# State-space stage: squares of three channel blocks added on GpSimd, one product of one column in place of three

## The chip, the core and the metric

The kernel runs on one core of a Trainium2 chip. A core has five engines that run their own instruction streams and meet at semaphores: TensorE (PE, matrix products into the PSUM banks), VectorE (DVE), ScalarE (ACT), GpSimd (POOL) and SyncE (SP, which here issues DMAs). The metric is the device time of one execution in microseconds (us), lower is better.

## What is computed

The reference is a small language-model tower: embedding, a test-time-training layer, a mixture of experts, a state-space (Mamba-2) layer and a tree-shaped feed-forward layer, over 128 batches of 128 tokens with 192 features. The change touches the end of the state-space layer alone:

```
y = jnp.moveaxis(ys, 0, 1) + x * D[None, None, :, None]
y = y.reshape(b, l, D_INNER)
y = y * jax.nn.silu(z)
y = y * jax.lax.rsqrt(jnp.mean(y * y, axis=-1, keepdims=True) + EPS) * norm_w
return jnp.einsum('bld,ed->ble', y, out_proj_w)
...
h = h + sigmoid(gate1) * out
```

D_INNER is 384, so `y` of one batch is held as three channel blocks of 128 partitions by 128 tokens. The mean of `y * y` runs over all 384 channels of a token, thus over the partitions of all three blocks.

## The kernel before

Function `mamba` is the state-space stage. It takes 128 batches in 32 groups of four (`GB = 4`); T = 128 tokens. All engines run the same hand-written software pipeline: `turns` calls an engine's `turn` once for each group, and a `turn` has four parts, one for each batch j of the group. A "turn" below means one such quarter, the work of one batch. The first and last few groups are written out and the rest is a loop. Nothing but the written order and the semaphore waits sets the order on an engine.

In one quarter the engines do this for batch n:

- DVE: `mean` of batch n-2 (L2510, writes `ms`), `decays` of batch n+1 (L2480, a scan over 768 elements of `row` and `eye`), `gated` of batch n (L2499 adds `skip` to the bank `y_bk`, L2502 multiplies `y` by `gz`), `masked` of batch n+1 (L2488, `dec` times a bank), two convolution taps (L2472, `pad` and `u`), `residual` of batch n-2 (L2519, needs `rs`), and two more taps (one in one quarter of four).
- ACT: among other work `square` of batch n (L2411, `sq` from `y`, 128 partitions by 384), after L2502.
- PE: `overlap` of n+1 (L2600), `products` of n (L2581), `operands` of n+1 (L2590), `stage` (L2549 and L2551, the input projection of the group after next) and `finish` of batch n-1: L2609, three products of one column that add the three blocks of `sq` over the partitions with a column of ones into column 192 of a bank, and L2612, three products of 192 columns, the output projection.
- POOL: `rstd` (L2348), `rs` = `ms` to the power -0.5, one instruction of 128 partitions by 1 element for each batch.

So the chain of a batch is L2502 on DVE, L2411 on ACT, L2609 and L2612 on PE, L2510 on DVE, L2348 on POOL, L2519 on DVE. `sq` and `y` have two buffers, picked by the parity of the batch.

In a row of the trace `p_bank` is a PSUM bank; every other tile of this stage (`p_sq`, `p_y`, `p_pad`, `p_u`, `p_row`, `p_eye`, `p_dec`, `p_skip`, `p_gz`, `p_h`) lies in SBUF.

Of the kernel before, what the change touches and what calls it, by code (L numbers as in the profile page):

```python
# [10 lines left out]
ALU = mybir.AluOpType  # L11
AX = mybir.AxisListType

B, T, D = 128, 128, 192
GB = 4
# [5 lines left out]
CREDIT = 1  # L21
# [20 lines left out]
class Mem:  # L42
# [5 lines left out]
    def sb(self, name, shape, dt=F32):  # L48
        return self.ctx.enter_context(self.nc.sbuf_tensor(f"{self.tag}_{name}", shape, dt))
# [4 lines left out]
    def sem(self, name):  # L54
        self.sems.append(self.sem_of_pool_dma(name))
        return self.sems[-1]
# [928 lines left out]
class OfGroup:  # L985
# [23 lines left out]
    def rstd(self, pool, g, half, applied):  # L1009
        pool.wait_ge(applied, g + CREDIT)  # L1010
        pool.wait_ge(self.var_ready, g + 1 + CREDIT)
        self.nc.gpsimd.tensor_tensor(self.rs[:, :], self.mv[:, :, 1], half[:, 0:GB], ALU.pow).then_inc(self.rstd_ready, 1)
# [1181 lines left out]
def second_layer(nc, a, s, keep):  # L2194

    with ExitStack() as ctx:
        m = Mem(nc, ctx, "layer1")
        keep.wi0, keep.wi1 = m.sb("wi0", [DL, NP]), m.sb("wi1", [2 * DH, NP])
        keep.wo = m.sb("wo", [128, DI // 128, D])
        keep.dt = m.sb("dt", [T, B, NH])  # L2200
        mamba_steps(nc, a, s, keep)
        mamba(nc, a, s, keep)
    feed_forward(nc, a, s, keep)
# [3 lines left out]
NZ = DI // 128  # L2207
# [6 lines left out]
def mamba(nc, a, s, keep):  # L2214
# [5 lines left out]
    with ExitStack() as ctx:  # L2220
        m = Mem(nc, ctx, "p6")
        sb, sem = m.sb, m.sem
# [3 lines left out]
        eye, ones = sb("eye", [T, NH, T]), sb("ones", [128, 1])  # L2226
# [6 lines left out]
        y, sq = sb("y", [128, 2, NZ, T]), sb("sq", [128, 2, NZ, T])  # L2233
        ms, rs, half = (sb(n, [T, 1]) for n in ("ms", "rs", "half"))
        bk = m.banks()
        x_bk, y_bk, o_bk = bk[4], bk[6], (bk[5], bk[7])
# [8 lines left out]
        y_done, y_added, y_ready, sq_ready, ss_done, out_done = (  # L2245
            sem("y_done"), sem("y_added"), sem("y_ready"), sem("sq_ready"), sem("ss_done"), sem("out_done"))
        ms_ready, rstd_ready, h_ready = sem("ms_ready"), sem("rstd_ready"), sem("h_ready")
        block = m.block()

        def turns(eng, turn):  # L2250

            for g in range(-2, 2):
                turn(g // 2, g % 2)
            with eng.Fori(1, NG // 2 - 2) as i:
                for r in range(2):
                    turn(i, r)
            for g in range(NG - 4, NG + 1):
                turn(g // 2, g % 2)
# [20 lines left out]
        def after(eng, sem_, n):  # L2279

            if not isinstance(n, int) or n > 0:
                eng.wait_ge(sem_, n + CREDIT)
# [56 lines left out]
        @block.gpsimd  # L2339
        def _(pool):  # L2340
            nc.gpsimd.memset(half[:, :], -0.5).then_inc(half_set, 1)
            pool.wait_ge(half_set, 1 + CREDIT)

            def rstd(n):
                pool.wait_ge(ms_ready, n + 1 + CREDIT)

                pool.wait_ge(h_ready, n + CREDIT)
                nc.gpsimd.tensor_tensor(rs[:, :], ms[:, :], half[:, :], ALU.pow).then_inc(rstd_ready, 1)  # L2348

            with pool.Fori(0, B) as n:  # L2350
                rstd(n)

        @block.scalar
        def _(act):
# [185 lines left out]
        @block.tensor  # L2540
        def _(pe):
            pe.wait_ge(weights_in, 16 * (2 + NCT + NZ + NH) + CREDIT)
            pe.wait_ge(tuned, 4 + CREDIT)
            at_z = lambda k: 128 * k
            at_c = lambda name: DI + 128 * BLOCK[name]

            def pair(w, x, banks, cols):
                for bank, col in zip(banks, cols):
                    nc.tensor.matmul(bank[:, :], wi0[:, col:col + 128], xt0[:, w.p, :], start=True, stop=False)  # L2549
                for bank, col, lo in zip(banks, cols, (0, DH)):  # L2550
                    last = nc.tensor.matmul(bank[:, :], wi1[lo:lo + DH, col:col + 128], xt1[lo:lo + DH, w.p, :], start=False, stop=True)  # L2551
                last.then_inc(pair_done, 1)

            def stage(w, x):

                if not w.here:
                    return
                if x == 0:
                    pe.wait_ge(xt_in[w.p], 48 * w.pairs + 48 + CREDIT)
                    after(pe, taken, NCT * w.g)  # L2560
                    after(pe, z_ready, NZ * (w.g - 1) + 1)
                    pair(w, x, bk[0:2], (at_c("x0"), at_c("x1")))
                elif x == 1:
                    after(pe, z_ready, NZ * w.g)
                    pair(w, x, bk[2:4], (at_c("x2"), at_c("b")))
                elif x == 2:
                    pe.wait_ge(taken, NCT * w.g + 2 + CREDIT)
                    pair(w, x, bk[0:2], (at_c("c"), at_z(0)))
                else:
                    pe.wait_ge(taken, NCT * w.g + 4 + CREDIT)  # L2570
                    pair(w, x, bk[2:4], (at_z(1), at_z(2)))

            def products(b):
                if not b.here:
                    return
                pe.wait_ge(x_ready, b.n + 1 + CREDIT)
                pe.wait_ge(mm_ready, b.n + 1 + CREDIT)
                after(pe, y_added, b.n)
                for h_ in range(NH):
                    lo, k = h_ % 2 * HP, h_ // 2  # L2580
                    last = nc.tensor.matmul(y_bk[lo:lo + HP, k * T:(k + 1) * T], xd[:, b.p, h_, :], mm[:, b.p, h_, :], start=True, stop=True)  # L2581
                last.then_inc(y_done, 1)

            def operands(b):
                if not b.here:
                    return
                pe.wait_ge(chan_ready, NCT * b.g + NCT + CREDIT)
                after(pe, x_ready, b.n)
                for k in range(NZ):
                    last = nc.tensor.transpose(x_bk[:, k * 128:(k + 1) * 128], xbc[:, b.gp, k, b.j, :], ident[:, :])  # L2590
                last.then_inc(x_flipped, 1)

            def overlap(b):

                if not b.here:
                    return
                pe.wait_ge(chan_ready, NCT * b.g + NCT + CREDIT)
                after(pe, mm_ready, b.n)
                after(pe, y_added, b.n - 1)
                nc.tensor.matmul(cb_at, xbc[:, b.gp, 3, b.j, :], xbc[:, b.gp, 4, b.j, :], start=True, stop=True).then_inc(cb_done, 1)  # L2600

            def finish(b):
                if not b.here:
                    return
                pe.wait_ge(sq_ready, b.n + 1 + CREDIT)
                after(pe, h_ready, b.n - 1)
                after(pe, ms_ready, b.n - 1)
                for k in range(NZ):
                    last = nc.tensor.matmul(o_bk[b.p][:, D:D + 1], sq[:, b.p, k, :], ones[:, :], start=(k == 0), stop=(k == NZ - 1))  # L2609
                last.then_inc(ss_done, 1)  # L2610
                for k in range(NZ):
                    last = nc.tensor.matmul(o_bk[b.p][:, 0:D], y[:, b.p, k, :], wo[:, k, :], start=(k == 0), stop=(k == NZ - 1))  # L2612
                last.then_inc(out_done, 1)

            def turn(i, r):
                old, now, far = (Group(i, r, d) for d in (-1, 0, 2))
                for j in range(GB):
                    overlap(now.batch(j + 1))
                    products(now.batch(j))
                    operands(now.batch(j + 1))  # L2620
                    stage(far, j)
                    finish(now.batch(j - 1) if j else old.batch(3))

            turns(pe, turn)
# [365 lines left out]
```

## Time and profile before

| what | us |
|---|---|
| median of 3 runs | 5211.76 (5204.22 to 5223.57) |
| the profiled execution | 5209.26 |
| its span, first to last instruction | 5207.2 |
| DVE busy over the whole span | 3333.3 (64%) |
| PE busy over the whole span | 3980.6 (76%) |
| POOL busy over the whole span | 1514.0 (29%) |

The shares over the span are means over stages with different limits. The state-space stage lies at about 4160 to 5030 us of the span; what the change is worth is read from the rows of that stretch.

### The profile page before, as it was taken

To read this page: it belongs to the slowest core of one execution; us is meant where nothing else is said; L and a number is where in the kernel's file an instruction comes from. 1 tells how busy PE (TensorE), PEld (TensorE's weight loads), DVE (VectorE), ACT (ScalarE), POOL (GpSimd) and SP (SyncE) were. 2 spreads that over 40 slices of the span, in tenths; PEclk is the share of its full clock that TensorE was granted. 3 is DMA by queue.
4 is the path that set the end of the run, shared out by engine and by line. 5 is a ranking of instruction groups with operands and counts; after the bars stand their busy time and mean duration, and the time that the engine had idled before them with its cause. 6 is when DMAs were issued, how large, how long until landed. Compare 5 with 4: busy or idle time off the path is not lost. (4 is left out here: it accounts for less than half of the span.)

```text
span 5207.2 us, 95429 instructions
## 1 busy us (share of the span) xinstructions
PE 3980.6 (76%) x28958; PEld 2430.5 (47%) x28959; DVE 3333.3 (64%) x9401; ACT 2439.6 (47%) x7205; POOL 1514.0 (29%) x1403
## 2 busy tenths in 40 slices
PE   5999993333333315998599999999997599999976
PEld 2444442333332314776255555555553255555543
DVE  4777777888787684885422233333444389999977
ACT  2555554555455353775011144442112477777755
POOL 4555541111111012442476000004653112222221
PEclk9999995555555666997799999999997699999977
DMA  3555554444455335764443233333555433333334
GB/s 111 189 189 192 189 182 116 92 91 92 93 104 109 66 71 148 214 215 121 146 127 124 63 92 91 91 91 110 142 142 157 116 114 110 109 108 111 111 110 134
DMA packets 677606, 648.81 MB, mean 125 GB/s; under 512 B 135049, under 2 KB 627929, under 8 KB 675289
## 3 DMA queue, kind: packets, MB, share of 16 engines
q1 hardware_dynamic: 640472, 569.84, 38.2%
q0 software_dynamic: 36864, 75.55, 5.2%
q8 instruction: 149, 2.44, 0.2%
q14 instruction: 121, 0.98, 0.1%
HBM read 346.55 MB, written 286.06 MB: 121 GB/s over the span
## 5 line engine op out<-in xcount | busy, mean ns | idle before, releaser
L826 PE MATMUL p_bank<-ttt_hist,p_mkc 4*16 4x64 f32 (+14 forms) x11520 | 363.1, 291 | 724.8 <-DMA ttt_hist<-p_gout 710.8
L826 PEld LDWEIGHTS p_bank<-ttt_hist,p_mkc 4*16 4x16 f32 (+14 forms) x11520 | 356.3, 126 | 731.9 <-DMA ttt_hist<-p_gout 665.4
L1721 DVE TENSOR_TENSOR p_hid<-p_sil,p_bank 128x512 f32<-128x512 f32 x192 | 132.0, 688 | 591.7 <-PE p_bank L1818 556.4
L1662 POOL DMA_INDIRECT ttt_hist<-s_ys,moe_idx x256 | 245.5, 959 | 857.9 <-DMA s_ys<-ttt_hist 701.6
L1673 ACT ACTIVATE p_sil<-p_bank 128x512 f32<-128x512 f32 x192 | 114.6, 597 | 746.4 <-PE p_bank L1809 746.4
L759 POOL TENSOR_TENSOR p_rstd<-p_varb,p_half 128x3 f32<-128x3 f32 x128 | 155.6, 1216 | 985.4 <-ACT p_varb L772 985.4
L2348 POOL TENSOR_TENSOR p_rs<-p_ms,p_half 128x1 f32<-128x1 f32 x128 | 231.8, 1811 | 634.8 <-DVE p_ms L2510 634.8
L2472 DVE SCALAR_TENSOR_TENSOR p_u<-p_pad,p_cw,p_u 128x512 f32<-128x512 f32 x480 | 346.9, 745 | 14.7 <-ACT p_u L2369 11.2
L1784 DVE COPY ttt_hist<-p_bank 128x384 f32<-128x384 f32 x136 | 75.7, 557 | 383.9 <-PE p_bank L1835 383.9
L1818 PEld LDWEIGHTS p_bank<-p_wdn,p_hid 128*128 128x128 f32 x1536 | 244.4, 189 | 142.5 <-issue 120.5
L1818 PE MATMUL p_bank<-p_wdn,p_hid 128*128 128x192 f32 x1536 | 299.9, 339 | 0.0
L1651 POOL DMA_INDIRECT s_xs<-ttt_hist,moe_idx x256 | 246.2, 962 | 133.6 <-issue 83.5
L2549 PE MATMUL p_bank<-p_xt,layer_wi 128*128 128x512 f32 x512 | 246.4, 604 | 27.6 <-DMA p_xt<-s_xt 19.3
L769 ACT ACTIVATE p_centred<-p_zc 128x64 f32<-128x64 f32 x384 | 94.4, 252 | 331.6 <-DVE p_zc L873 313.8
L1807 PE MATMUL p_bank<-p_xt,p_wg 128*128 128x512 f32 x384 | 197.6, 596 | 34.5 <-DMA p_xt<-s_xt 33.8
L2480 DVE TENSOR_TENSOR_SCAN p_dec<-p_row,p_eye 128x768 f32<-128x768 f32 x128 | 223.6, 1747 | 0.0
L335 ACT ACTIVATE p_me<-keep_mask,p_eta 128x256 f32<-128x256 f32 x384 | 167.1, 498 | 120.2 <-DVE p_eta L474 120.2
L1809 PE MATMUL p_bank<-p_xt,p_wgu 64*128 64x512 f32 x768 | 217.3, 642 | 0.0
L1843 PE MATMUL p_bank<-ttt_hist 64*128 64x192 f32 (+1 forms) x544 | 204.5, 456 | 0.0
L1842 PE MATMUL p_bank<-ttt_hist 64*128 64x192 f32 (+1 forms) x544 | 204.5, 456 | 0.0
L803 ACT ACTIVATE p_cev<-p_bank 128x384 f32<-128x384 f32 x240 | 98.3, 496 | 217.2 <-PE p_bank L826 217.2
L1807 PE MATMUL p_bank<-p_xt,p_wu 128*128 128x512 f32 x384 | 197.0, 594 | 0.0
(427 smaller groups left out, 10866.9 us busy)
## 6 DMA issues: line engine op xcount, KB each, us to landing
p_row<-s_da SPq DMA_DIRECT2D x128, 384.0 KB, 3.6
p_h<-s_h SPq DMA_DIRECT2D x96, 384.0 KB, 3.7
s_h<-p_h SPq DMA_DIRECT2D x96, 384.0 KB, 2.9
s_xs<-p_zeros SPq DMA_DIRECT2D x16, 1632.0 KB, 13.4
ttt_hist<-s_xs SPq DMA_DIRECT2D x136, 192.0 KB, 2.4
s_ys<-ttt_hist SPq DMA_DIRECT2D x136, 192.0 KB, 2.0
s_zc<-p_zc SPq DMA_DIRECT2D x128, 192.0 KB, 1.9
s_qz<-p_qz SPq DMA_DIRECT2D x128, 192.0 KB, 2.0
```

Of the source, the lines that this page charges most:

```text
L826: last = nc.tensor.matmul(bk[o + kk // 2][32 * r:32 * r + C, col:col + HD], mkc[0:k, q, b, h * C:(h + 1) * C], hist[0:k, q * CB + b, h * H ...
L1651: nc.gpsimd.indirect_dma_start(out=s.xs, out_offset=at(k, b), in_=hist[:, b, :], in_offset=None).then_inc(scattered, 16)
L1662: nc.gpsimd.indirect_dma_start(out=found[i % 2][:, (2 * x + k) * GB + j, :], out_offset=None, in_=s.ys, in_offset=at(k, b)).then_inc(fetch ...
L1807: nc.tensor.matmul(bank[:, :], w0[:, 128 * k:128 * (k + 1)], xt0[:, p, :], start=True, stop=False)
L1809: last = nc.tensor.matmul(bank[:, :], wgu1[lo:lo + DH, 128 * k:128 * (k + 1)], xt1[lo:lo + DH, p, :], start=False, stop=True)
L1818: last = nc.tensor.matmul(bk[4 + 2 * p + j // 2][:, j % 2 * D:(j % 2 + 1) * D], hid[:, r % 2, j * T:(j + 1) * T], wdn[:, k, :], start=(k = ...
L1842: nc.tensor.matmul(outs[0], cols[0:DH, 128:256], rest[x][0:DH, lo:hi], start=False, stop=True)
L1843: return nc.tensor.matmul(outs[1], cols[DH:128, 128:256], rest[x][DH:128, lo:hi], start=False, stop=True)
L2348: nc.gpsimd.tensor_tensor(rs[:, :], ms[:, :], half[:, :], ALU.pow).then_inc(rstd_ready, 1)
L2472: nc.vector.scalar_tensor_tensor(out=u[:, k, :, :], in0=pad[:, k, :, v:v + T], scalar=cw[:, k, v:v + 1], in1=u[:, k, :, :], op0=ALU.mult, ...
L2480: nc.vector.tensor_tensor_scan(flat(dec[:, :, :]), row[:, b.j, :], flat(eye[:, :, :]), 0.0, ALU.mult, ALU.add).then_inc(dec_ready, 1)
L2549: nc.tensor.matmul(bank[:, :], wi0[:, col:col + 128], xt0[:, w.p, :], start=True, stop=False)
```

## The change

POOL adds the three blocks of `sq` into the first one, with two additions of 128 partitions by 128 elements for each batch, and PE's `finish` then makes one product of one column instead of three. PE waits for the new semaphore `folded` where it waited for `sq_ready`; POOL waits for `sq_ready`, and between its two additions for its own `half_folded`. POOL's loop over single batches becomes the pipeline of the other engines: in a quarter it makes `rstd` of batch n-2 and then `fold` of batch n.

```diff
-            def rstd(n):
-                pool.wait_ge(ms_ready, n + 1 + CREDIT)
-
-                pool.wait_ge(h_ready, n + CREDIT)
+            def rstd(b):
+                if not b.here:
+                    return
+                pool.wait_ge(ms_ready, b.n + 1 + CREDIT)
+
+                pool.wait_ge(h_ready, b.n + CREDIT)
                 nc.gpsimd.tensor_tensor(rs[:, :], ms[:, :], half[:, :], ALU.pow).then_inc(rstd_ready, 1)
 
-            with pool.Fori(0, B) as n:
-                rstd(n)
+            def fold(b):
+
+                if not b.here:
+                    return
+                pool.wait_ge(sq_ready, b.n + 1 + CREDIT)
+                nc.gpsimd.tensor_tensor(sq[:, b.p, 0, :], sq[:, b.p, 0, :], sq[:, b.p, 1, :], ALU.add).then_inc(half_folded, 1)
+                pool.wait_ge(half_folded, b.n + 1 + CREDIT)
+                nc.gpsimd.tensor_tensor(sq[:, b.p, 0, :], sq[:, b.p, 0, :], sq[:, b.p, 2, :], ALU.add).then_inc(folded, 1)
+
+            def turn(i, r):
+                old, now = (Group(i, r, d) for d in (-1, 0))
+                for j in range(GB):
+                    rstd(now.batch(j - 2) if j >= 2 else old.batch(j + 2))
+                    fold(now.batch(j))
+
+            turns(pool, turn)
...
             def finish(b):
                 if not b.here:
                     return
-                pe.wait_ge(sq_ready, b.n + 1 + CREDIT)
+                pe.wait_ge(folded, b.n + 1 + CREDIT)
                 after(pe, h_ready, b.n - 1)
                 after(pe, ms_ready, b.n - 1)
-                for k in range(NZ):
-                    last = nc.tensor.matmul(o_bk[b.p][:, D:D + 1], sq[:, b.p, k, :], ones[:, :], start=(k == 0), stop=(k == NZ - 1))
-                last.then_inc(ss_done, 1)
+                nc.tensor.matmul(o_bk[b.p][:, D:D + 1], sq[:, b.p, 0, :], ones[:, :], start=True, stop=True).then_inc(ss_done, 1)
```

POOL's stream in the loop of this stage, before: after the constant one instruction for each batch, `rs` from `ms`, between register and branch instructions.

```order
L2341 MEMSET p_half 128x1
L2350 UNCONDITIONAL_BRANCH
L2350 ISA
L2347 REGISTER_ALU
L2348 TENSOR_TENSOR p_rs<-p_ms,p_half 128x1
L2350 REGISTER_ALU
L2350 COMPARE_AND_BRANCH
```

POOL's stream in the same loop now (lines of the changed file): the same instruction for batch n-2 is L2351, and behind it stand the two additions of batch n, L2358 and L2360.

```order
L2350 REGISTER_ALU
L2351 TENSOR_TENSOR p_rs<-p_ms,p_half 128x1
L2357 ISA
L2358 TENSOR_TENSOR p_sq<-p_sq 128x128
L2360 TENSOR_TENSOR p_sq<-p_sq 128x128
```

So `rs` of the next batch in turn now stands behind two additions that wait for ACT.

PE's stream of one quarter in the written-out turns, before: `operands`, `stage`, `finish`, and the next `overlap` and `products`.

```order
L2590 MATMUL p_bank<-keep_ident,p_xbc 128x128 x3
L2549 MATMUL p_bank<-p_xt,layer_wi 128x512 x2
L2551 MATMUL p_bank<-p_xt,layer_wi 128x512 x2
L2609 MATMUL p_bank<-p_ones,p_sq 128x1 x3
L2612 MATMUL p_bank<-layer_wo,p_y 128x192 x3
L2600 MATMUL p_bank<-p_xbc 128x128
L2581 MATMUL p_bank<-p_mm,p_xd 64x128 x6
```

The same place now, with the line numbers of the changed file:

```order
L2607 MATMUL p_bank<-keep_ident,p_xbc 128x128 x3
L2566 MATMUL p_bank<-p_xt,layer_wi 128x512 x2
L2568 MATMUL p_bank<-p_xt,layer_wi 128x512 x2
L2625 MATMUL p_bank<-p_ones,p_sq 128x1
L2627 MATMUL p_bank<-layer_wo,p_y 128x192 x3
L2617 MATMUL p_bank<-p_xbc 128x128
L2598 MATMUL p_bank<-p_mm,p_xd 64x128 x6
```

Nothing has moved on PE; two of the three products of one column are gone. DVE, ACT and SP keep their streams.

## Rows read from the trace of the kernel before

**Rows 1.** Stretches: us; busy PE, PEld, DVE, ACT, POOL (instructions); PEclk, DMA, GB/s.

```profile
4200.00:4980.00 780.00, 758.43 (x4408) 455.38 (x4407) 772.61 (x1161) 568.30 (x1466) 217.22 (x118) 1.00 0.35 109
...
5010.00:5015.00 5.00, 4.11 (x37) 3.46 (x39) 4.96 (x10) 1.91 (x8) 2.11 (x2) 1.00 0.00 2
```

**Rows 2.** Waits, 4500 to 4905 us: total us, times, longest.

```profile
POOL p_rs L2348 <- DVE p_ms L2510: 291.1, 62, 4.9
...
PEld p_bank L2600 <- DVE p_mm L2488: 16.2, 30, 0.6
```

**Rows 3.** Timeline of DVE, one quarter and a row before: start us, us, instruction, count.

```profile
4607.42 0.75 DVE L2472 SCALAR_TENSOR_TENSOR p_u<-p_pad,p_cw,p_u 128x512 f32<-128x512 f32 x1
...
4610.52 0.15 DVE L2510 TENSOR_SCALAR p_ms<-p_bank 128x1 f32<-128x1 f32 x1
4610.59 1.75 DVE L2480 TENSOR_TENSOR_SCAN p_dec<-p_row,p_eye 128x768 f32<-128x768 f32 x1
...
4613.30 0.95 DVE L2488 TENSOR_TENSOR p_mm<-p_dec,p_bank 128x768 f32<-128x768 f32 x1
4614.16 1.41 DVE L2472 SCALAR_TENSOR_TENSOR p_u<-p_pad,p_cw,p_u 128x512 f32<-128x512 f32 x2
4615.49 0.41 DVE L2519 SCALAR_TENSOR_TENSOR p_h<-p_bank,p_rs,p_h 128x192 f32<-128x192 f32 x1
4615.81 1.40 DVE L2472 SCALAR_TENSOR_TENSOR p_u<-p_pad,p_cw,p_u 128x512 f32<-128x512 f32 x2
4617.14 0.15 DVE L2510 TENSOR_SCALAR p_ms<-p_bank 128x1 f32<-128x1 f32 x1
```

**Rows 4.** Timeline of ACT, the squares of two batches.

```profile
4606.75 0.57 ACT L2411 ACTIVATE p_sq<-p_y 128x384 f32<-128x384 f32 x1
...
4613.41 0.52 ACT L2411 ACTIVATE p_sq<-p_y 128x384 f32<-128x384 f32 x1 [2.06 <-DVE p_y L2502]
```

**Rows 5.** Timeline of PE, the products of `finish` in this quarter and the next.

```profile
4612.58 0.83 PE L2609 MATMUL p_bank<-p_ones,p_sq 128*128 128x1 f32 x6
4613.27 1.22 PE L2612 MATMUL p_bank<-layer_wo,p_y 128*128 128x192 f32 x6
...
4618.85 0.83 PE L2609 MATMUL p_bank<-p_ones,p_sq 128*128 128x1 f32 x6
```

**Rows 6.** Timeline of POOL, beside a scan and at the stage's end.

```profile
4610.83 1.84 POOL L2348 TENSOR_TENSOR p_rs<-p_ms,p_half 128x1 f32<-128x1 f32 x1 [4.90 <-DVE p_ms L2510]
...
5018.70 0.54 POOL L2348 TENSOR_TENSOR p_rs<-p_ms,p_half 128x1 f32<-128x1 f32 x1 [2.13 <-DVE p_ms L2510]
```

**Rows 7.** POOL by line: duration ns min/median/max, first and last start us.

```profile
L237 POOL TENSOR_TENSOR p_junk_pool<-p_half x96: 182/194/313, 30.8 to 727.8; 128x1 f32<-128x1 f32 x96
...
L262 POOL TENSOR_TENSOR p_h0u<-p_h,p_bup x32: 1806/1822/1832, 55.9 to 754.2; 128x768 f32<-128x768 f32 x32
```

**Rows 8.** Timeline of POOL and DVE in the first stage.

```profile
322.71 1.83 POOL L262 TENSOR_TENSOR p_h0u<-p_h,p_bup 128x768 f32<-128x768 f32 x1
...
323.69 0.89 DVE L474 TENSOR_SCALAR p_eta<-p_eta 128x3 f32<-128x3 f32 x1
...
329.86 0.16 DVE L474 TENSOR_SCALAR p_eta<-p_eta 128x3 f32<-128x3 f32 x1
```

**Rows 9.** Timeline of POOL and DVE near 2234 us, and POOL by line.

```profile
2233.68 1.58 POOL L1012 TENSOR_TENSOR p_nh_rs<-p_nh_mv,p_half 128x4 f32<-128x4 f32 x1 [0.66 <-DVE p_nh_mv L1007]
...
2233.45 0.95 DVE L1232 TENSOR_TENSOR p_zq<-p_zq,p_rs 128x768 f32<-128x768 f32 x1
2234.32 0.15 DVE L1016 SCALAR_TENSOR_TENSOR p_nt_shift<-p_nt_mv,p_nt_rs 128x4 f32<-128x4 f32 x1
...
L1012 POOL TENSOR_TENSOR p_ny_rs<-p_ny_mv,p_half x32: 1007/1007/1009, 2007.8 to 2405.0; 128x4 f32<-128x4 f32 x32
```

**Rows 10.** Timeline of ACT and POOL: an ACT result that POOL waits for.

```profile
1375.47 0.30 ACT L772 ACTIVATE p_varb<-p_squares,p_eps 128x3 f32<-128x3 f32 x1
...
1375.85 0.85 POOL L759 TENSOR_TENSOR p_rstd<-p_varb,p_half 128x3 f32<-128x3 f32 x1 [11.62 <-ACT p_varb L772]
```

More of the change, by code:

```diff
@@ L2247, in mamba @@
         ms_ready, rstd_ready, h_ready = sem("ms_ready"), sem("rstd_ready"), sem("h_ready")
+        half_folded, folded = sem("half_folded"), sem("folded")
         block = m.block()
```

## Prediction

> **What bounds the kernel now.** I read the busy time by stretch first, then the waits of the stage, then one quarter of each engine's timeline. In the steady part of the state-space stage, 780 us long, DVE is busy for 772.61 us, 99%, and PE for 758.43 us [rows 1]. Both look full, so the waits decide which of them sets the pace. PE's work on L2600 waits for DVE's L2488 (16.2 us in 405 us), while POOL idles for 291.1 us waiting for DVE [rows 2]. DVE's own timeline has no wait: a quarter runs from one L2510 to the next, 4610.52 to 4617.14, and its instructions stand end to end [rows 3]. The mean quarter is 6.54 us (4 x 32 batches; 780 us hold 780 / 6.54 = 119 quarters). So DVE is the bound, and a change gains here only if it shortens DVE's quarter; it loses what it adds to it. DVE's idle time in the whole stretch is 780 - 772.61 = 7.4 us, which is the most that a relief of any other engine can give back in it.
>
> **What is removed.** PE loses two of three products of one column. The group of L2609 runs from 4612.58 to the start of L2612 at 4613.27, 0.69 us [rows 5]; two thirds of that is 0.46 us for each batch, 119 x 0.46 = 55 us of PE time in the stretch. It lies beside DVE's full quarter, so on the path I count it at nothing: PE will wait 0.46 us longer for L2488. PE's share falls from 97% to about (6.36 - 0.46) / 6.54 = 90%. In 5010 to 5015 PE was busy for only 4.11 of 5 us, 82%, at a granted clock of 1.00, which is 2.4 GHz [rows 1], so I expect the clock to stay there.
>
> **What is added on POOL.** The size 128 x 128 is not in the trace. An addition of 768 elements takes 1822 ns (median) and a multiplication of 1 element 194 ns [rows 7]; the line between them has a slope of (1822 - 194) / 767 = 2.12 ns for an element, so 128 elements take an estimated 194 + 127 x 2.12 = 463 ns. Two for a batch, with some 0.08 us between them, are 1.0 us. POOL waits 291.1 us in 405 us, 4.7 us in a quarter [rows 2], so its time alone is covered. Nothing else stands in its queue but L2348: `rs` of batch n-1 now stands behind the folds of batch n.
>
> **Is the chain late?** L2411 of the batch ends at 4613.41 + 0.52 = 4613.93 [rows 4], and `finish` of that batch starts on PE at 4618.85 [rows 5]: 4.92 us of room for 1.0 us of work, or 2 to 3 us if each fold first waits for a DVE instruction. L2510 of batch n-1 comes at 4617.14, after the folds are done, so L2348 starts as before, and L2519, its reader, comes some 5 us after L2510 (4610.52 to 4615.49 [rows 3]). No wait on `folded` decides anything in the steady part.
>
> **What DVE pays.** Here is the term that decides. POOL and DVE do not read SBUF independently of each other. L2348 takes 0.54 us beside an idle DVE, but 1.84 us beside the scan, whose two inputs lie in SBUF: it starts at 4610.83 and ends at 4612.67, 0.33 us after the scan's end at 4612.34 [rows 3, 6]. So POOL is held by DVE for as long as the scan runs. The other direction shows too: while POOL adds 768 elements (322.71 to 324.54), DVE's L474 takes 0.89 us instead of 0.16 and ends 0.04 us after POOL [rows 8]. That is DVE held by POOL, though L474 is an instruction with one input, not two.
>
> Which side is first in the new place? L2411 ends at 4613.93, and POOL starts some 0.08 us after an ACT result (L772 ends at 1375.47 + 0.30 = 1375.77, L759 starts at 1375.85 [rows 10]), at 4614.01. DVE is then in L2488, which reads one SBUF tile and one bank, and the first tap starts at 4614.16 with two SBUF inputs. The first fold is ahead by 0.15 us and would end at 4614.47. Three quarters of four look like this one; in the fourth the square ends at 4607.32 and the tap starts at 4607.42 [rows 3, 4], so that the tap may be first.
>
> - Fold ahead: the tap is held till the fold has read, at most 4614.47 - 4614.16 = 0.31 us. The second fold then arrives inside the first tap, waits for its end, and goes in ahead of the second tap. That POOL gets in between two DVE instructions that stand end to end is seen near 2234 us: L1012 waits for the end of L1232 at 2234.40 and ends 0.86 us later, 0.14 us less than its 1.007 us alone, although L1016, with two SBUF inputs, had already started at 2234.32 [rows 9]. The second fold then needs its 0.46 us less that same 0.14, 0.32 us, and the second tap is late by up to that. Sum 0.63 us for a quarter.
> - Tap ahead: one collision, about 0.3 us, and the second fold falls into L2519, which reads a bank and one SBUF tile.
>
> The low end of one collision is the time of the reads alone, 128 x 2.12 = 0.27 us. So a quarter grows by 0.27 us (one collision, reads alone) to 0.63 us (two whole ones). No row shows a DVE instruction with two SBUF inputs that meets a streaming POOL addition, so I take the middle, 0.45 us: 119 x 0.45 = 54 us, with bounds of 119 x 0.27 = 32 and 119 x 0.63 = 75 us.
>
> The Trainium skill has a rule for this case, and it speaks against the change: SBUF — State Buffer, section "Who interferes with whom", says that a DVE instruction with two SBUF inputs contends with a GpSimd instruction that reads SBUF, and that whichever issues second is blocked until the first is done. The row of L2348 beside the scan agrees in the one direction. Read by the letter, the rule gives the upper end, 75 us and 5284 us; the middle that I take gives 5263 us.
>
> **The edges.** In the last few batches, where DVE has no taps, the folds lengthen the way from L2411 to L2609 by about 1.0 us while the product behind them gets 0.46 us shorter; that is at most 0.5 us for each of some four batches, 2 us, and lies inside the noise. Nothing outside the stage changes.
>
> **The sum.** The profiled execution took 5209.26 us (span 5207.2). With 54 us more it is 5263 us. The median of the runs, 5211.76, lies 2.5 us above the profiled execution, which changes nothing.
>
> **Rivals.**
> - *DVE is not held.* If POOL's reads only fill what DVE leaves free, the folds wait and DVE loses nothing. For it: the one row of DVE held by POOL is of another kind of instruction, and L2348's wait beside the scan [rows 6] would look the same if DVE simply always went first. Against it: L1012 gets in as soon as L1232 ends [rows 9]. Then both folds are done by the end of the next scan at the latest, within the 4.92 us or a few tenths beyond, which PE makes up with its 0.46 us. Time: 5209 us, at most 7 less. This one ends on the other side, not slower. It decides as soon as the taps keep their 0.75 us. Chance 0.33.
> - *PE was the bound after all.* Then 119 x 0.46 = 55 us come back and the time is 5154 us. DVE's 99% and PE's waits for L2488 speak against it [rows 1, 2]; 7.4 us is the ceiling unless DVE's instructions themselves hide waits for PE. Chance 0.03.
> - *Each fold costs a whole instruction.* If the folds reach every kind of DVE instruction, both hold DVE for their whole 0.46 us: 119 x 0.92 = 110 us, 5319 us. Against it: only SBUF readers are seen to be held. Chance 0.07.
>
> **How the numbers follow.** My forecast, slower by 32 to 75 us, has a chance of 0.57, the rivals 0.33, 0.03 and 0.07. A measurement of this kernel can tell about 0.5%, 26 us, from no change. Slower by more than that: 0.57 + 0.07 less a little for a forecast that comes out at its low end, 0.62. Within it: 0.33 and that little, 0.35. Faster: 0.03. The range has to reach the first rival, so it begins at 5204, 5 us under the profiled execution, and ends at 5290, just above the upper bound of the forecast; left out are the third rival, the second, and little else.
>
> **What would show it.** In the profile of the changed kernel the taps of L2472 (L2489 in the changed file) next to the folds should rise from 0.75 us to about 1.0 us, DVE stays at 99% and the quarter grows to about 7.0 us; the additions on POOL take 0.5 to 1.2 us, the longer ones those that meet a tap; PE's wait for L2488 grows, at an unchanged clock. If the taps stay at 0.75 us and the folds alone are long, the first rival holds. If DVE shows waits for `folded` or `rs`, or PE's clock is at half in the stage, the reasoning on the chain or the clock is wrong.

## The result, and the profile after

The changed kernel takes 5249.35 us (median of 6 runs, 5242.39 to 5257.30) against 5218.03 us before (6 runs, 5204.22 to 5223.57): a ratio of 1.0065, 95% interval 1.0054 to 1.0077. It is 31 us slower by the medians, 28 to 40 us by the interval. The forecast was 5263 us, range 5204 to 5290.

First the busy time by stretch of the changed kernel, with the columns of [rows 1]: stretch; us; busy PE, PEld, DVE, ACT, POOL with the number of instructions; PEclk, DMA share, GB/s.

```profile
4200.00:4980.00 780.00, 682.87 (x3746) 383.95 (x3746) 771.60 (x1103) 539.76 (x1400) 349.77 (x335) 1.00 0.33 104
```

DVE is as full as before, 99%, but it gets through 1103 instructions in the stretch where it made 1161. PE has fallen from 758.43 to 682.87 us, its granted clock is still 1.00, 2.4 GHz, and the waits of the changed kernel from 4500 to 4905 us (total us, times, longest) say what it does with the difference:

```profile
POOL p_rs L2351 <- DVE p_ms L2527: 134.6, 59, 2.5
...
POOL p_sq L2358 <- ACT p_sq L2428: 80.5, 59, 1.5
PE p_bank L2617 <- DVE p_mm L2505: 47.4, 43, 1.3
...
PEld p_bank L2617 <- DVE p_mm L2505: 36.0, 28, 1.4
```

Before, the same two waits were 16.2 us for the weight loads [rows 2] and 5.6 us for PE itself:

```profile
PE p_bank L2600 <- DVE p_mm L2488: 5.6, 18, 0.3
```

So PE waits for `masked` (L2505, L2488 before) for 47.4 + 36.0 us in place of 5.6 + 16.2. No wait of PE or DVE for `folded` or for `rs` is among them. So the chain through POOL is early enough, and DVE alone got slower. Where, the timeline of DVE and POOL in two quarters shows (start us, us, instruction, count):

```profile
4603.65 1.72 DVE L2489 SCALAR_TENSOR_TENSOR p_u<-p_pad,p_cw,p_u 128x512 f32<-128x512 f32 x2
4605.29 0.40 DVE L2536 SCALAR_TENSOR_TENSOR p_h<-p_bank,p_rs,p_h 128x192 f32<-128x192 f32 x1
...
4609.05 0.95 DVE L2505 TENSOR_TENSOR p_mm<-p_dec,p_bank 128x768 f32<-128x768 f32 x1
4609.91 1.84 DVE L2489 SCALAR_TENSOR_TENSOR p_u<-p_pad,p_cw,p_u 128x512 f32<-128x512 f32 x2
```

```profile
4603.50 0.45 POOL L2358 TENSOR_TENSOR p_sq<-p_sq 128x128 f32<-128x128 f32 x1 [1.33 <-ACT p_sq L2428]
4604.03 0.79 POOL L2360 TENSOR_TENSOR p_sq<-p_sq 128x128 f32<-128x128 f32 x1
...
4609.88 0.45 POOL L2358 TENSOR_TENSOR p_sq<-p_sq 128x128 f32<-128x128 f32 x1 [1.45 <-ACT p_sq L2428]
4610.42 0.79 POOL L2360 TENSOR_TENSOR p_sq<-p_sq 128x128 f32<-128x128 f32 x1
```

The first of these is a quarter with three taps, the second one with four. Before, the first two taps took 1.53 us in a quarter with three taps, and 1.41 us in the others [rows 3]:

```profile
4601.34 1.53 DVE L2472 SCALAR_TENSOR_TENSOR p_u<-p_pad,p_cw,p_u 128x512 f32<-128x512 f32 x2
4602.79 0.41 DVE L2519 SCALAR_TENSOR_TENSOR p_h<-p_bank,p_rs,p_h 128x192 f32<-128x192 f32 x1
4603.12 0.74 DVE L2472 SCALAR_TENSOR_TENSOR p_u<-p_pad,p_cw,p_u 128x512 f32<-128x512 f32 x1
```

Now they take 1.72 and 1.84: 0.19 and 0.43 us more. Below, an instruction is called held by as much as it takes longer than it does undisturbed. `masked` and the residual step beside them keep 0.95 and 0.40 to 0.41 us. The second addition takes 0.79 us instead of 0.45, as it is held in its turn. That the taps hold the whole loss is read from one row of the page, the group of all 480 taps of the stage (busy us, mean ns), first of before, then of the changed kernel:

```profile
L2472 DVE SCALAR_TENSOR_TENSOR p_u<-p_pad,p_cw,p_u 128x512 f32<-128x512 f32 x480 | 346.9, 745 | 14.7 <-ACT p_u L2369 11.2
```

```profile
L2489 DVE SCALAR_TENSOR_TENSOR p_u<-p_pad,p_cw,p_u 128x512 f32<-128x512 f32 x480 | 384.5, 822 | 15.3 <-ACT p_u L2386 11.6
```

That is 37.6 us more. From the start of the first tap to the start of the stage's last L2502 (L2519 after) the traces take 843.0 us before and 880.6 us after, 37.5 us more: the same sum. (The two profiled executions differ by 5257.3 - 5209.26 = 48 us; the other 10.5 us lie ahead of the first tap, in code that the change doesn't touch, and in the runs below the first tap starts anywhere between 4171 and 4187 us, behind stages that are the same in all of them.)

Below, "quarter" is the mean of 112 quarters, from batch 8 to batch 120: 6.541 us before, 6.855 us after. "Taps" is the busy time of the 480 taps on the page.

### The profile page after: what moved, and what is told of

The parts are those of the page before. It is cut to its first block and busy times, and to the rows that moved or that the text cites. A ratio compares the mean times of both kernels' runs of the same rounds, so it can differ in the third digit from the quotient of the medians.

```text
span 5255.4 us, 94436 instructions
## 1 busy us (share of the span) xinstructions
PE 3942.1 (75%) x28446; PEld 2373.5 (45%) x28447; DVE 3372.4 (64%) x9401; ACT 2434.5 (46%) x7205; POOL 1676.6 (32%) x1659
## 5 line engine op out<-in xcount | busy, mean ns | idle before, releaser
L2489 DVE SCALAR_TENSOR_TENSOR p_u<-p_pad,p_cw,p_u 128x512 f32<-128x512 f32 x480 | 384.5, 822 | 15.3 <-ACT p_u L2386 11.6
L2351 POOL TENSOR_TENSOR p_rs<-p_ms,p_half 128x1 f32<-128x1 f32 x128 | 235.5, 1840 | 275.2 <-DVE p_ms L2527 275.2
```

The source lines that it names most:

```text
L2489: nc.vector.scalar_tensor_tensor(out=u[:, k, :, :], in0=pad[:, k, :, v:v + T], scalar=cw[:, k, v:v + 1], in1=u[:, k, :, :], op0=ALU.mult, ...
```

## Experiments

The theory: the loss is DVE's taps, with two inputs in SBUF, being held while POOL reads SBUF; PE's relief is worth nothing. The rivals: PE's relief gives something back; POOL's new place in the chain (waits, writes, a late `rs`) costs the time.

**Each half alone.** The first kernel is the one before with one product of a column instead of three and nothing on POOL; it leaves the second and third block of squares out of the mean.

```diff
-                for k in range(NZ):
-                    last = nc.tensor.matmul(o_bk[b.p][:, D:D + 1], sq[:, b.p, k, :], ones[:, :], start=(k == 0), stop=(k == NZ - 1))
-                last.then_inc(ss_done, 1)
+                nc.tensor.matmul(o_bk[b.p][:, D:D + 1], sq[:, b.p, 0, :], ones[:, :], start=True, stop=True).then_inc(ss_done, 1)
```

> The PE part alone: one product of one column, which waits for the square as before; POOL adds nothing, so the squares of the second and third channel block are left out of the mean. Theory H (POOL's reads hold DVE's taps, and DVE sets the pace): the quarter stays at 6.54 us, taps at 0.745 us, ratio to before 0.998 to 1.001; PE's wait for DVE's L2488 grows by about 0.46 us in a quarter. Rival P (the loss comes from PE's side, its new wait or its lower load): with the load lowered alone the quarter changes too, and where PE was the bound it falls by up to 0.46 us, ratio about 0.99.

Measured: 5209.49 us (10 runs) against 5208.79, ratio 0.9998 (0.9986 to 1.0009), quarter 6.540 us. PE's busy time from 4500 to 4905 us falls from 394.19 to 368.28 us, 0.42 us for each of 62 batches, and is worth nothing.

The second is the changed kernel with the additions written to a tile `spare` that nobody reads; PE makes its three products, after the same wait.

```diff
-                nc.gpsimd.tensor_tensor(sq[:, b.p, 0, :], sq[:, b.p, 0, :], sq[:, b.p, 1, :], ALU.add).then_inc(half_folded, 1)
+                nc.gpsimd.tensor_tensor(spare[:, :], sq[:, b.p, 0, :], sq[:, b.p, 1, :], ALU.add).then_inc(half_folded, 1)
...
-                nc.tensor.matmul(o_bk[b.p][:, D:D + 1], sq[:, b.p, 0, :], ones[:, :], start=True, stop=True).then_inc(ss_done, 1)
+                for k in range(NZ):
+                    last = nc.tensor.matmul(o_bk[b.p][:, D:D + 1], sq[:, b.p, k, :], ones[:, :], start=(k == 0), stop=(k == NZ - 1))
```

> The POOL part alone: the two additions write a tile that nobody reads, PE keeps its three products (and the wait for the additions). Theory H: the same taps as in the changed kernel, the first one 0.86 us and the second 0.94 us, quarter 6.54 + 0.31 = 6.85 us, the stage 40 us longer, ratio 1.006 to 1.009. Rival P: as before, ratio 1.000, since PE's load is the old one.

Measured: 5249.37 us, ratio 1.0071 (1.0049 to 1.0092), quarter 6.872 us, and on its page

```profile
L2491 DVE SCALAR_TENSOR_TENSOR p_u<-p_pad,p_cw,p_u 128x512 f32<-128x512 f32 x480 | 386.4, 826 | 15.3 <-ACT p_u L2388 11.7
```

POOL's half alone makes the whole loss. The result of the additions and who waits for it play no part.

**Reads or writes, and how long.** Three kernels with PE's three products, one run each (before in the same set: 5215.13 us, 7 runs from 5210.94 to 5227.33). The quarter and the taps are read from the traces. In the first, POOL makes one multiplication of one element and then two memsets of 128 x 128 at the place of the additions; in the second two copies of 128 x 128 of `sq` in their place; in the third, the kernel of `spare` has twice the width.

```diff
+                nc.gpsimd.memset(spare[0][:, :], 0.0)
+                nc.gpsimd.memset(spare[1][:, :], 1.0).then_inc(folded, 1)
```

> POOL writes two tiles of 128 x 128 with a constant where the additions were, behind one multiplication of a single element that carries the waits; it reads no tile of that size. PE keeps its three products. If it is POOL's reads that hold DVE: taps at 0.745 us, quarter 6.54 us. If any access of POOL to SBUF does, its writes too: taps longer by 0.1 us and more, quarter 6.7 us or above.

```diff
-                nc.gpsimd.memset(spare[0][:, :], 0.0)
-                nc.gpsimd.memset(spare[1][:, :], 1.0).then_inc(folded, 1)
+                nc.gpsimd.tensor_copy(spare[0][:, :], sq[:, b.p, 0, :])
+                nc.gpsimd.tensor_copy(spare[1][:, :], sq[:, b.p, 2, :]).then_inc(folded, 1)
```

> POOL copies the first and the third block of the squares into spare tiles (one input of 128 elements each, where an addition has two), behind one multiplication of a single element that carries the waits. PE keeps its three products. If a tap is held for as long as POOL reads, and two inputs are read one after the other, a copy holds for half of an addition: some 0.10 us on a tap where the addition took 0.20. If the hold is a fixed price of each collision, 0.20 us.

```diff
-                nc.gpsimd.tensor_tensor(spare[:, :], sq[:, b.p, 0, :], sq[:, b.p, 1, :], ALU.add).then_inc(half_folded, 1)
+                nc.gpsimd.tensor_tensor(spare[:, :, :], sq[:, b.p, 0:2, :], sq[:, b.p, 1:3, :], ALU.add).then_inc(half_folded, 1)
```

> POOL's two additions with 256 elements in place of 128, into a spare tile; PE keeps its three products. If the hold follows the elements that POOL reads: the second tap is late by about 0.4 us where 128 elements made it 0.20, the first by about 0.1 + 0.2 = 0.3 us, the quarter near 7.2 us. If it is a fixed price of each collision: as in the changed kernel, 6.85 us.

| POOL beside the taps | time, us | quarter, us | taps, us | more than 346.9 |
|---|---|---|---|---|
| two memsets | 5213.29 | 6.541 | 346.9 | 0.0 |
| two copies | 5226.65 | 6.603 | 354.2 | 7.3 |
| two additions of 128 (the change, median of 6) | 5249.35 | 6.855 | 384.5 | 37.6 |
| two additions of 256 | 5326.74 | 7.419 | 453.1 | 106.2 |

Writes hold nothing, a copy little, an addition much, and a wider one more than twice as much. The memset kernel keeps PE's wait for POOL and the place of `rs` behind the new work, so these, too, cost nothing by themselves. The rows of the lines of the memset and the copy kernels, 4500 to 4905 us, show the difference on POOL too (busy us, mean ns): the memsets run through the taps unheld, the copies wait for them.

```profile
L2363 POOL MEMSET p_spare<- 128x128 f32 x62 | 12.7, 204 | 0.0
```

```profile
L2363 POOL COPY p_spare<-p_sq 128x128 f32<-128x128 f32 x61 | 46.1, 756 | 0.0
```

For an addition the length of the hold can be worked out. In the changed kernel the first tap after the first addition takes 855 ns in three quarters of four and 977 ns in the other (medians; 745 before). In the first of the two quarters shown above the addition starts at 4603.50 and the tap at 4603.65, held for 0.11 us: 4603.76 is 0.26 us after the addition's start. In the second they start at 4609.88 and 4609.91, and 0.03 + 0.23 is 0.26 again. In the kernel of 256 elements:

```profile
4614.65 0.73 POOL L2360 TENSOR_TENSOR p_spare<-p_sq 128x256 f32<-128x256 f32 x1 [1.33 <-ACT p_sq L2430]
```

```profile
4614.80 2.27 DVE L2491 SCALAR_TENSOR_TENSOR p_u<-p_pad,p_cw,p_u 128x512 f32<-128x512 f32 x2
```

The first tap there takes 1125 ns, 0.38 more: 0.15 + 0.38 = 0.53 us after the addition's start, twice 0.26. So at these two sizes the hold ends some 2.05 ns for each element after the addition starts. That is short of the addition's end by 0.19 us at 128 elements (0.45) and by 0.20 at 256 (0.73): a tail of the same length in which DVE is free again. I take the end of the hold for the end of the addition's reads, since writes alone hold nothing; the trace has no mark for it. A copy fits the same picture with a shorter time: where it starts 0.02 us ahead of the first tap, that tap takes 819 ns, 0.07 more, so its hold ends 0.09 us after its start. That is a third of an addition's 0.26 us, not the half that was expected, and the second tap, expected to lose 0.10 us beside copies, loses 0.03. The wide kernel came out above its expectation of 7.2 us a quarter, with 7.419: its second tap loses 0.47 us (1216 ns against 744 where nothing holds it), not 0.4, and its first 0.38, not 0.3.

The second addition fits as well. In the second quarter shown it arrives inside the first tap, at 4610.42, and takes 0.79 us, so it ends at 4611.21, and its hold, by the tail above, 0.19 us earlier, at 4611.02. The second tap (942 ns, the end of the 1.84) starts at 4609.91 + 1.84 - 0.94 = 4610.81: held for 0.21 us, and its excess is 942 - 743 = 0.20. POOL does get in between two DVE instructions that stand end to end.

The Trainium skill, SBUF — State Buffer, section "Who interferes with whom", says that a DVE instruction with two SBUF inputs contends with a GpSimd instruction that reads SBUF and not with one that only writes it; the memsets (0.0 us) and the additions (37.6 us) agree. Blocking until the other instruction is done, as the prediction read it, is not what the runs show for the taps: the hold ends 0.19 us before the addition does. It does fit the one row on which the prediction had rested this direction: L474, an instruction with one input, ends 0.04 us after POOL's addition of 768 elements [rows 8]. So that row is another case, and no run here tests it further. L472 just ahead of it, which reads a bank and one SBUF tile, keeps its 0.55 us beside the same addition:

```profile
323.23 0.55 DVE L472 TENSOR_TENSOR p_qz<-p_bank,p_brq 128x384 f32<-128x384 f32 x1
```

**The additions at another place.** If reads beside two-input instructions are all, the whole change must cost nothing when POOL reads beside DVE's other steps. In this kernel the first addition waits for `tapped` of the quarter's first tap, so that it gets in behind the second tap and reads beside the residual step, and the second addition waits for `y_ready` of the next batch, so that it reads beside `masked`. Both read one SBUF tile and a bank.

```diff
+                if w.here:
+                    pool.wait_ge(tapped, NTAPS * w.g + at + 1 + CREDIT)
                 nc.gpsimd.tensor_tensor(sq[:, b.p, 0, :], sq[:, b.p, 0, :], sq[:, b.p, 1, :], ALU.add).then_inc(half_folded, 1)
...
+                if then.here:
+                    pool.wait_ge(y_ready, then.n + 1 + CREDIT)
                 nc.gpsimd.tensor_tensor(sq[:, b.p, 0, :], sq[:, b.p, 0, :], sq[:, b.p, 2, :], ALU.add).then_inc(folded, 1)
```

> The changed kernel with its additions at other times: the first one waits until the first tap of its quarter is done, so that it arrives inside the second tap and reads beside L2536, which has one input in SBUF; the second one waits for the next batch's product with the gate, and reads beside L2505, which has one input in SBUF. The same instructions, and the same work on PE. Theory H: no tap is held, taps back at about 0.745 us, quarter 6.54 us, ratio to before 0.998 to 1.001. Rival: POOL's reads hold whatever DVE runs; then L2505 or L2536 grow by 0.1 to 0.2 us each and the ratio stays near 1.006.

In the kernel that ran under this expectation the edit was not in force (a second definition of the stage, that of the changed kernel, stood behind the edited one). What ran was the changed kernel once more: 5248.94 us (6 runs), ratio 1.0069 (1.0052 to 1.0086), quarter 6.855 us, a repeat of the result. With the edit in force:

> The changed kernel with its additions at other times: the first one waits until the first tap of its quarter is done, so that it arrives inside the second tap and reads beside L2536, which has one input in SBUF; the second one waits for the next batch's product with the gate, and reads beside L2505, which has one input in SBUF. The same instructions, and the same work on PE as in the changed kernel. Theory H (POOL's reads hold only DVE instructions with two inputs in SBUF): no tap is held, all taps at about 0.745 us, quarter 6.54 us, ratio to before 0.998 to 1.001. Rival: POOL's reads hold whatever DVE runs; then L2505 and L2536 grow by 0.1 to 0.2 us each and the ratio stays near 1.006.

Measured: 5244.68 us, ratio 1.0054 (1.0035 to 1.0073): nearly as slow, and yet the quarter is 6.610 us, with three of the four back to before within 1 ns (6737, 6737, 6613 against 6737, 6738, 6613 ns) and taps of 354.6 us. Two things were left, and the trace names both. In the remaining kind, the quarter with three taps, the second tap needs the first tap's result, so the end of the first tap releases it and POOL's addition at once:

```profile
4607.98 1.83 DVE L2500 SCALAR_TENSOR_TENSOR p_u<-p_pad,p_cw,p_u 128x512 f32<-128x512 f32 x2
```

```profile
4608.80 0.46 POOL L2360 TENSOR_TENSOR p_sq<-p_sq 128x128 f32<-128x128 f32 x1 [1.07 <-DVE p_u L2500]
```

The second tap (1047 ns) starts at 4607.98 + 1.83 - 1.05 = 4608.76 and is held by 0.30: to 4609.06, which is 0.26 after the addition's start, the same figure as above. The tap is the one held although its recorded start lies 0.04 us ahead of the addition's; in the other three kinds the addition comes 0.16 us behind the second tap's start and waits for its end (0.90 us instead of 0.46). The hold is 0.30 us in one quarter of four, 9 us in all. And in the last batches, where there are no taps, each second addition waited for the next batch, and `finish` for it (waits from 5000 to 5050 us of this kernel):

```profile
PEld p_bank L2636 <- POOL p_sq L2369: 15.4, 8, 3.7
DVE p_ms L2538 <- issue: 12.9, 6, 2.6
PE p_bank L2636 <- POOL p_sq L2369: 12.7, 8, 3.4
```

From batch 120 to the stage's last L2502 it took 44.4 us instead of 34.0, and from there to the end of the kernel 195.1 instead of 187.5. So this placement gave back the taps and lost 18 us at the stage's end. The next kernel mends both: in the quarter of three taps the first addition waits for the second tap, and in the last six batches both follow the square at once.

```diff
-                taps = ((new, 8), (new, 12), (far, 0), (far, 4))
+                taps = ((new, 8), (new, 13), (far, 0), (far, 4))
...
-                    second_half(now.batch(j - 1) if j else old.batch(3), now.batch(j))
+                    if (taps[j - 1][0] if j else new).here:
+                        second_half(now.batch(j - 1) if j else old.batch(3), now.batch(j))
                     first_half(now.batch(j), *taps[j])
+                    if not taps[j][0].here:
+                        second_half(now.batch(j), None)
```

> The changed kernel with the additions at other places, all of the change kept. The first addition waits for the end of the first tap of a quarter (in the quarter with three taps: of the second), the second for y_ready of the next batch, so that they read beside the residual step and beside masked; in the last six batches, where DVE has no taps, both follow the square at once. Theory (the loss is DVE held while POOL reads beside two-input taps, and nothing else): all taps at 0.74 to 0.75 us in all four quarters, mean quarter 6.54 us as before, no extra time at the end of the stage, ratio 0.998 to 1.002. Rival (POOL's additions cost DVE something wherever they are placed): quarter of 6.65 us or more, ratio above 1.003. Second rival (the stage's end costs its 10 to 18 us through POOL's later rs, not through the wait for the next batch): quarter 6.54 us, ratio near 1.002 to 1.003.

Measured: 5214.73 us (10 runs) against 5205.49 (13 runs), ratio 1.0016 (1.0004 to 1.0028), quarter 6.570 us. Three quarters are as before; in the one of three taps the third is now held by 0.09 us:

```profile
4609.64 0.46 POOL L2360 TENSOR_TENSOR p_sq<-p_sq 128x128 f32<-128x128 f32 x1 [1.86 <-DVE p_u L2503]
```

```profile
4609.81 0.84 DVE L2503 SCALAR_TENSOR_TENSOR p_u<-p_pad,p_cw,p_u 128x512 f32<-128x512 f32 x1
```

The tap starts 0.17 us after the addition and is held by 0.09: 0.26 a fourth time. The taps of its page are 350.9 us, 4.0 us over before, and the way from the first tap to the last L2502 is 847.1 us, 4.1 over 843.0. The end of the stage costs nothing more (187.3 us). The times say 9 us over before, 2 to 15 by the interval. So nearly the whole loss of the change goes, with all its additions still made, by the place of POOL's reads alone; PE waits for `folded` there for up to 1.1 us a quarter, its weight loads for up to 1.8, and DVE doesn't feel it. The expected 6.54 us was missed by the third tap, which the placement had left out.

**What DVE's time is worth.** The opposite test takes work off DVE. In the kernel before, `mean` (L2510) is moved to ACT:

```diff
+                nc.scalar.activation(ms[:, :], o_bk[b.p][:, D:D + 1], ACT.Identity, scale=1.0 / DI, bias=eps[:, :]).then_inc(ms_ready, 1)
...
-                nc.vector.tensor_scalar(ms[:, :], o_bk[b.p][:, D:D + 1], 1.0 / DI, EPS_GATED, ALU.mult, ALU.add).then_inc(ms_ready, 1)
```

> The kernel before with the mean (L2510, 0.15 us on DVE, 0.07 us from its start to that of the next instruction) on ACT, ahead of the operand products there. If DVE alone sets the pace: quarter 6.54 - 0.07 = 6.47 us, 128 x 0.07 = 9 us less, ratio 0.998. If ACT's later results reach DVE in time no longer: 1.000 or above.

Measured: 5200.61 us (12 runs), ratio 0.9986 (0.9976 to 0.9996), quarter 6.479 us: 0.062 us for each batch, 8 us in all, arrive in the time. Then the residual step goes as well: ACT multiplies the bank by `rs` into `hs`, and POOL, no longer folding, adds `hs` to `h` beside `masked`.

```diff
+                nc.scalar.activation(hs[:, b.p, :], o_bk[b.p][:, 0:D], ACT.Copy, scale=rs[:, :]).then_inc(scaled, 1)
...
+                    pool.wait_ge(y_ready, then.n + 1 + CREDIT)
+                nc.gpsimd.tensor_tensor(h[:, b.gp, b.j, :], h[:, b.gp, b.j, :], hs[:, b.p, :], ALU.add).then_inc(h_ready, 1)
...
-                nc.vector.scalar_tensor_tensor(out=h[:, b.gp, b.j, :], in0=o_bk[b.p][:, 0:D], scalar=rs[:, :], in1=h[:, b.gp, b.j, :],
-                                               op0=ALU.mult, op1=ALU.add).then_inc(h_ready, 1)
```

> The kernel before with work taken off DVE by the same rule: the mean (L2510) goes to ACT, the product o_bk * rs of the residual step goes to ACT, and POOL adds it into h (128 x 192), in a place where DVE reads only one SBUF tile (beside masked); PE keeps its three products of one column, there is no fold. DVE loses 0.06 + 0.33 us of its quarter. Theory (DVE is the bound, and POOL is free of charge where DVE doesn't read two SBUF tiles): the quarter falls from 6.54 to 6.2 us by DVE, but PE, busy 6.3 us of it, becomes the bound at about 6.3 us: 128 x 0.24 = 30 us less, ratio 0.993 to 0.996. Rival (POOL's addition of 192 elements holds DVE there too, 0.2 to 0.4 us): quarter 6.4 to 6.55 us, ratio 0.998 to 1.001.

Measured: 5168.56 us (4 runs), ratio 0.9935 (0.9916 to 0.9953), quarter 6.216 us: faster than both kernels of this case, by 37 us than the one before (5205.49 us in the same set) and by some 80 than the changed one. DVE lost 0.068 + 0.328 us of its quarter (from the start of `mean` and of the residual step to that of the next instruction). In two of the four kinds of quarter 0.39 us of it arrive, in the other two 0.26: there a tap that needs the result of the one before it now stands right behind it, where the residual step had stood between them, and it starts 0.12 us later. POOL's addition and `masked` run beside each other, both unheld:

```profile
4608.22 0.59 POOL L2368 TENSOR_TENSOR p_h<-p_h,p_hs 128x192 f32<-128x192 f32 x1 [4.71 <-DVE p_y L2551]
4608.77 0.55 POOL L2351 TENSOR_TENSOR p_rs<-p_ms,p_half 128x1 f32<-128x1 f32 x1
```

```profile
4608.06 0.95 DVE L2537 TENSOR_TENSOR p_mm<-p_dec,p_bank 128x768 f32<-128x768 f32 x1
4608.93 2.86 DVE L2521 SCALAR_TENSOR_TENSOR p_u<-p_pad,p_cw,p_u 128x512 f32<-128x512 f32 x4
```

The quarter is below the 6.3 us at which PE was expected to become the bound. Now both engines are full (4300 to 4900 us of this kernel):

```profile
4300.00:4900.00 600.00, 597.78 (x3569) 370.58 (x3565) 592.39 (x748) 498.12 (x1376) 105.52 (x192) 1.00 0.35 115
```

Is PE, at 99.6%, the bound now, so that the products which the change removes would count at last? One addition is put back, beside L2499, and PE makes two products of one column:

```diff
+                if then.here:
+                    pool.wait_ge(dec_ready, then.n + 1 + CREDIT)
+                nc.gpsimd.tensor_tensor(sq[:, b.p, 0, :], sq[:, b.p, 0, :], sq[:, b.p, 1, :], ALU.add).then_inc(folded, 1)
...
-                for k in range(NZ):
+                for k in (0, 2):
```

> The kernel of e10_h_pool with one addition of the change: POOL adds block 1 of the squares to block 0 beside L2499 (one SBUF tile and a bank), and PE makes two products of one column instead of three, 0.23 us less PE work for a batch. Theory (with DVE shortened PE is the bound, so that the products removed now count): quarter 6.1 to 6.2 us, 0.1 us or more below that of e10_h_pool, ratio 0.990 to 0.993. Rival (PE's time is still hidden behind DVE): the quarter of e10_h_pool within 0.03 us. Second rival (the addition holds DVE): longer than e10_h_pool by 0.1 us or more.

Measured: 5170.90 us (4 runs), ratio 0.9939 (0.9919 to 0.9960), quarter 6.216 us, the same as without the fold; PE is busy for 579.40 of the 600 us instead of 597.78.

```profile
4300.00:4900.00 600.00, 579.40 (x3386) 350.31 (x3385) 592.35 (x750) 497.17 (x1373) 149.85 (x290) 1.00 0.36 116
```

The rival holds: DVE is still the bound, and a busy share of 99.6% was no proof that PE was. PE does wait for `folded` in this kernel, but each of the four kinds of quarter takes the same time in both within 1 ns (6475, 5812, 6350, 6225 against 6474, 5812, 6351, 6225 ns), which a wait that ate up PE's gain would hit only by chance. The addition itself is free at this place.

## Why the prediction was right, point by point

- *DVE is the bound, PE's relief counts at nothing.* Right, and shown from both sides: less PE work alone 0.9998, less DVE work alone 0.9986 and 0.9935. PE's wait for `masked` grew as said, its busy share fell to 682.87 / 780 = 88% (90% said), the clock stayed.
- *Two additions of 463 ns with 0.08 us between them, and a chain that is not late.* Right: 454 ns (4500 to 4905 us), 0.08 us, no wait of PE or DVE for them in the steady part.
- *DVE is held.* Right in its cause: reads of POOL beside instructions with two SBUF inputs, the fold ahead of the first tap by 0.15 us, the second one getting in ahead of the second tap. The first rival (DVE is not held) falls with the taps of 384.5 us, the second (PE was the bound) with 0.9998, the third (each fold costs its whole time on every kind of instruction) with `masked` at 0.95 us and 0.31 us for a quarter instead of 0.92.
- *The size of the hold.* This term was too large: 0.31 + 0.32 us as the upper end, 0.45 taken, and 0.314 measured (0.316, 0.188, 0.436 and 0.313 in the four kinds of quarter, the second of them the one with three taps). For the upper end I let the hold last until the addition ends. It ends 0.26 us after the addition's start; less the lead of 0.15 that is 0.11 for the first tap, and 0.20 for the second. The figure was on the table: 128 x 2.12 = 0.27 us stood there as the reads alone, but as the price of one collision, with no lead taken off and no second collision beside it. With it the sum would have been 0.31 x 119 = 37 us, against the 54 us forecast and the 37.5 us that the traces show. That 0.314 lies inside the bounds of 0.27 to 0.63 is partly luck: the low bound stood for one collision, and there are two, each shorter than its own term. And the row that spoke for DVE being held at all, L474 [rows 8], showed a hold to the addition's end that the taps don't have.
- *The fourth quarter.* I left open whether the tap is first there. It is in none: where the square comes latest the addition still leads by 0.03 us, and that quarter pays most (0.436 us, first tap 977 ns), since nearly all of the 0.26 us is left when the tap starts.
- *The edges.* Right: 187.6 us from the last L2519 to the end, 187.5 before.

## What to carry to other kernels

Before work goes to an idle POOL, look at what DVE runs at that time: here POOL's additions cost DVE's instructions with two SBUF inputs 0.26 us at 128 elements, less the lead they had, beside instructions with one SBUF tile and a bank they were free, and a semaphore wait could choose between the two. Other kinds of DVE instruction have to be measured. The busy shares of 97% and 99% did not tell which engine was the bound; one run with a little work taken off each did: taken off PE it was worth nothing, taken off DVE it came back in the time (0.062 of 0.068 us a quarter, then 0.326 of 0.396). And the same POOL that lost 31 us by folding took part in a gain of 37 us by adding elsewhere.

## What the runs showed of the hardware that was not expected

The hold of a tap is shorter than the addition that holds it: 0.26 us of 0.45 at 128 elements, 0.53 of 0.73 at 256. A copy of 128 elements, one input, holds a tap by 0.03 to 0.07 us only, though it is itself held from 0.29 to 0.76 us. Why its hold ends after 0.09 us, a third of an addition's, stays open. And POOL's `rs`, one element, runs in 0.55 us in the last two kernels, where it no longer meets the scan, against 1.84 before: it was held by the scan all along, at no cost to the time, since nobody waited for it.
